# The last batch's last FFN tile moved behind the weighted sums, with its output put together gate last

### What is the reference?

```python
xn = layernorm(x)                                   # over the last axis
q, k, v = (gelu(xn @ W1 + b1) @ W2 + b2 for each)   # 256 -> 256 -> 256
scores = tril(q @ k.T) / sqrt(256 * 512)
o = scores @ v
s = (o - mean(o)) * rsqrt(var(o) + 1e-5) * ln_w + ln_b
h = relu(xn @ quantised(W1).T + b1)                 # 256 -> 1024, weights in {-1, 0, 1}
g = silu(h @ quantised(W2).T + b2)                  # 1024 -> 256
out = x + s * g
```

### What does the change do?

In the last batch alone:

- TensorE multiplies the FFN output of tile 3 behind the weighted sums and not ahead of them. For this its last batch is taken out of the hardware loop and stands as code of its own.
- GpSimd no longer makes `ln_w * g` of tiles 0 and 1, nor the offsets of tiles 2 and 3. It keeps the offset of tiles 0 and 1 and the two pows.
- VectorE makes `ln_w * g` of tiles 0 and 1, the offset of tile 2, and tile 3 as x + g * (o * rstd * ln_w + ln_b), in four operations behind the bias of the FFN, of which two need no silu.
- ScalarE's silu of tile 3 goes behind its mean squares of `o`.

```diff
--- before.py
+++ after.py
@@ -152,8 +152,10 @@
         z_hi_made, z_split = sem("z_hi_made"), sem("z_split")
         v_hi_made, v_split = sem("v_hi_made"), sem("v_split")
         s_hi_made, s_split = sem("s_hi_made"), sem("s_split")
-        silu_made, gw_made, last_gw_made, gb_part, gb_made = (
-            sem("silu_made"), sem("gw_made"), sem("last_gw_made"), sem("gb_part"), sem("gb_made"))
+        last_gb_made, s3_scaled, s3_made, s3_gated = (
+            sem("last_gb_made"), sem("s3_scaled"), sem("s3_made"), sem("s3_gated"))
+        silu_made, gw_made, last_gb_part, gb_part, gb_made = (
+            sem("silu_made"), sem("gw_made"), sem("last_gb_part"), sem("gb_part"), sem("gb_made"))
         v_shift_made, v_centred = sem("v_shift_made"), sem("v_centred")
         o_ms_made, o_var_made, o_rstd_made = sem("o_ms_made"), sem("o_var_made"), sem("o_rstd_made")
         out_made, stored = sem("out_made"), sem("stored")
@@ -304,18 +306,10 @@
                     nc.gpsimd.tensor_tensor(o_rstd[:, half], o_var[:, half], neg_half[:, half],
                                             ALU.pow).then_inc(o_rstd_made, 1)
 
-                if last:
-                    pool.wait_ge(silu_made, 2 * i + 1)
-                    nc.gpsimd.tensor_tensor(gw[:, 0:2], y[:, 0:2], row[:, ROW_LNW:ROW_LNW + 1].broadcast_to((P, 2, C)),
-                                            ALU.mult).then_inc(last_gw_made, 1)
-                    offset(0, 2, 1, (last_gw_made, 1))
-                    offset(2, 1, 2, (gw_made, 2 * i + 1))
-                    offset(3, 1, 3, (gw_made, 2 * i + 2))
-                    o_rstd_of(0)
-                else:
-                    offset(0, 2, 1, (gw_made, 2 * i + 1))
+                offset(0, 2, 1, (gw_made, 2 * i + 1))
+                if not last:
                     offset(2, 2, 2, (gw_made, 2 * i + 2))
-                    o_rstd_of(0)
+                o_rstd_of(0)
                 o_rstd_of(1)
 
             pool.wait_ge(rows_loaded, 16)
@@ -407,7 +401,6 @@
                     silu(2, 2, 3 * i + 3)
                 else:
                     silu(2, 1, 3 * i + 2)
-                    silu(3, 1, 3 * i + 3)
                 if first:
                     act.wait_ge(v_shift_made, CK + 1)
                 else:
@@ -422,6 +415,8 @@
                         act.wait_ge(o_ms_made, 4 * i + t + 1)
                         nc.scalar.activation(o_var[:, half], o_ms[:, half], ACT.Identity,
                                              bias=eps[:, 0:1]).then_inc(o_var_made, 1)
+                if last:
+                    silu(3, 1, 3 * i + 3)
 
             batch(0, first=True)
             with act.Fori(1, B - 1) as i:
@@ -625,8 +620,7 @@
                     s_scale(j)
                     s_lo(j - 1)
                 s_lo(TT - 1)
-                if not last:
-                    gate(0, 2, 1)
+                gate(0, 2, 1)
                 y_bias(AT_Y1, 2, 1, 3 * i + 2)
 
 
@@ -634,10 +628,7 @@
                 def weigh(t):
                     dve.wait_ge(o_summed, 4 * i + t + 1)
                     dve.wait_ge(o_ms_made, 4 * i + t + 1)
-                    if last and t < 2:
-                        dve.wait_ge(last_gw_made, 1)
-                    else:
-                        dve.wait_ge(gw_made, 2 * i + (t - 1 if last else 1 + t // 2))
+                    dve.wait_ge(gw_made, 2 * i + 1 + t // 2)
                     nc.vector.tensor_tensor(gw[:, t], bank[(AT_O + t) % BANKS][:, 0:C], gw[:, t],
                                             ALU.mult).then_inc(o_read, 1)
 
@@ -658,16 +649,32 @@
                     finish((0, 1), 1, 1)
                     finish((2, 3), 2, 2)
                 else:
+                    weigh(0)
                     gate(2, 1, 2)
-                    y_bias(AT_Y1 + 1, 3, 1, 3 * i + 3)
-                    weigh(0)
-                    gate(3, 1, 3)
                     weigh(1)
                     weigh(2)
+                    dve.wait_ge(gw_made, 2 * i + 2)
+                    nc.vector.tensor_tensor(y[:, 2], y[:, 2], row[:, ROW_LNB], ALU.mult).then_inc(last_gb_part, 1)
+                    dve.wait_ge(last_gb_part, 1)
+                    nc.vector.tensor_tensor(x_all[:, i, 2], x_all[:, i, 2], y[:, 2], ALU.add).then_inc(last_gb_made, 1)
                     finish((0, 1), 1, 1)
-                    weigh(3)
-                    finish((2,), 2, 2)
-                    finish((3,), 2, 3)
+
+                    dve.wait_ge(o_rstd_made, 2 * i + 2)
+                    dve.wait_ge(o_summed, 4 * i + TT)
+                    nc.vector.scalar_tensor_tensor(gw[:, 3], bank[(AT_O + 3) % BANKS][:, 0:C], o_rstd[:, 3:4],
+                                                   row[:, ROW_LNW], ALU.mult, ALU.mult).then_inc(s3_scaled, 1)
+                    y_bias(AT_Y1 + 1, 3, 1, 3 * i + 3)
+                    dve.wait_ge(s3_scaled, 1)
+                    nc.vector.tensor_tensor(gw[:, 3], gw[:, 3], row[:, ROW_LNB], ALU.add).then_inc(s3_made, 1)
+                    dve.wait_ge(last_gb_made, 1)
+                    dve.wait_ge(o_read, 4 * i + 3)
+                    nc.vector.scalar_tensor_tensor(x_all[:, i, 2], gw[:, 2], o_rstd[:, 2:3], x_all[:, i, 2],
+                                                   ALU.mult, ALU.add).then_inc(out_made, 1)
+                    dve.wait_ge(s3_made, 1)
+                    dve.wait_ge(silu_made, 2 * i + 3)
+                    nc.vector.tensor_tensor(gw[:, 3], gw[:, 3], y[:, 3], ALU.mult).then_inc(s3_gated, 1)
+                    dve.wait_ge(s3_gated, 1)
+                    nc.vector.tensor_tensor(x_all[:, i, 3], x_all[:, i, 3], gw[:, 3], ALU.add).then_inc(out_made, 1)
 
             batch(0, first=True)
             with dve.Fori(1, B - 1) as i:
@@ -745,7 +752,7 @@
                                           for part in ("lo", "hi") for f in range(FT)])
                 last.then_inc(y_summed, 1)
 
-            def batch(i, first=False):
+            def batch(i, first=False, last=False):
 
                 pe.wait_ge(xT_hi_made, 2 * i + 2)
                 for m in range(6):
@@ -807,7 +814,8 @@
                     split_product(dst[:, 0:S_COLS[j]], [(z[a][:, k, j * P:(j + 1) * P], g[b][:, k, j * P:T])
                                                         for a, b in FULL for k in range(CK)]).then_inc(s_summed, 1)
                 ffn_out(i, AT_Y1, (2,))
-                ffn_out(i, AT_Y1 + 1, (3,))
+                if not last:
+                    ffn_out(i, AT_Y1 + 1, (3,))
 
                 pe.wait_ge(v_split, i + 1)
                 for t in range(TT):
@@ -815,13 +823,16 @@
                     dst = claim(i, AT_O + t)
                     split_product(dst[:, 0:C], [(s[a][:, S_AT[j] + (t - j) * P:S_AT[j] + (t - j + 1) * P], v[b][:, j])
                                                 for a, b in FULL for j in range(t + 1)]).then_inc(o_summed, 1)
+                if last:
+                    ffn_out(i, AT_Y1 + 1, (3,))
 
             fold_weights()
             transpose_x0()
             fold_biases()
             batch(0, first=True)
-            with pe.Fori(1, B) as i:
+            with pe.Fori(1, B - 1) as i:
                 batch(i)
+            batch(B - 1, last=True)
 
 
 def kernel(**inputs):
```

### What did one profiled run look like?

The page is one execution under the profiler, slowest core; times in us unless marked ns, Lnnn a source line. Parts: engine busy times, 40 slices in busy tenths (PEclk is TensorE's granted clock), DMA queues, the critical chain, the costliest instruction groups (busy, mean ns, idle before and its releaser), DMA issues. The chain is left out here.

```text
span 320.7 us, 5784 instructions
## 1 busy us (share of the span) xinstructions
PE 308.6 (96%) x1850; PEld 274.2 (86%) x1850; DVE 240.6 (75%) x552; ACT 230.2 (72%) x424; POOL 133.6 (42%) x111
## 2 busy tenths in 40 slices
PE   7997899999999999999999999999999999999992
PEld 6875699879997899888998899888998799988992
DVE  3789967788759777797768887697777887586684
ACT  2999444998469963898549973799548984599433
POOL 2033734444281733426263542618245342700254
PEclk9997799999999999999999999999999999999997
DMA  7942530310005000320003200130003100010001
GB/s 243 372 163 95 179 133 0 131 68 0 3 2 175 20 0 0 131 66 0 0 0 131 65 0 0 65 132 0 0 0 131 66 0 0 1 65 1 0 0 65
DMA packets 15769, 20.07 MB, mean 63 GB/s; under 512 B 1936, under 2 KB 12688, under 8 KB 15760
## 3 DMA queue, kind: packets, MB, share of 16 engines
q1 hardware_dynamic: 15056, 19.04, 17.4%
q10 hardware_dynamic: 704, 0.93, 0.8%
HBM read 15.74 MB, written 4.22 MB: 62 GB/s over the span
## 5 line engine op out<-in xcount | busy, mean ns | idle before, releaser
L563 DVE TENSOR_TENSOR r_lo<-bank,r_hi 128x512 fp32r<-128x512 f32 x64 | 42.5, 688 | 17.0 <-ACT bank L385 17.0
L384 ACT ACTIVATE r_hi<-bank,col 128x512 fp32r<-128x512 f32 x64 | 48.6, 759 | 0.0
L385 ACT ACTIVATE bank<-bank,col 128x512 f32<-128x512 f32 x64 | 47.1, 736 | 0.0
L295 POOL TENSOR_TENSOR y<-y,row 128x512 f32<-128x512 f32 (+1 forms) x17 | 20.9, 1231 | 52.2 <-DVE gw L590 52.1
L708 PE MATMUL bank<-xT_lo,w1q 128*128 128x512 f32 x128 | 41.1, 402 | 0.0
L708 PE MATMUL bank<-xT_hi,w1q 128*128 128x512 f32 x128 | 41.0, 402 | 0.0
L288 POOL TENSOR_TENSOR v_lo<-v,v_hi 128x1024 fp32r<-128x1024 f32 x8 | 19.2, 2402 | 48.3 <-ACT v_hi L395 48.3
L279 POOL TENSOR_TENSOR y<-y,xn 128x512 f32<-128x512 f32 x14 | 23.3, 1665 | 37.1 <-DMA xn<-x_norm_rows 37.1
L708 PE MATMUL bank<-w2q,r_lo 128*128 128x256 f32 x256 | 35.8, 281 | 0.0
L399 ACT ACTIVATE y<-y 128x512 f32<-128x512 f32 (+1 forms) x17 | 10.3, 608 | 35.4 <-DVE y L581 35.4
L708 PE MATMUL bank<-w2q,r_hi 128*128 128x256 f32 x256 | 35.3, 279 | 0.0
(11 more groups left out here) (117 smaller groups left out, 701.4 us busy)
## 6 DMA issues: line engine op xcount, KB each, us to landing
out<-x_all SPq DMA_DIRECT2D x15, 256.0 KB, 2.4
x_all<-in_x SPq DMA_DIRECT2D x7, 512.0 KB, 3.6
y<-in_x_t SPq DMA_DIRECT2D x7, 512.0 KB, 3.3
xn<-x_norm_rows SPq DMA_DIRECT2D x7, 512.0 KB, 3.5
x_all<-in_w1t SPq DMA_DIRECT2D x1, 1024.0 KB, 7.3
x_all<-in_w2t SPq DMA_DIRECT2D x1, 1024.0 KB, 11.4
row<-in_rows ACTq DMA_DIRECT2D x1, 512.0 KB, 6.8
x_all<-in_x SPq DMA_DIRECT2D x1, 256.0 KB, 3.1
```

The lines of the kernel that those rows point to most:

```text
L295: nc.gpsimd.tensor_tensor(y[:, part], y[:, part], row[:, ROW_LNB:ROW_LNB + 1].broadcast_to((P, tiles, C)), ALU.mult).then_inc(gb_part, 1)
L384: nc.scalar.activation(r["hi"][:, f], pre[:], ACT.Relu, bias=b1)
L385: nc.scalar.activation(pre[:], pre[:], ACT.Relu, bias=b1).then_inc(f1_whole, 1)
L563: nc.vector.tensor_tensor(r["lo"][:, f], bank[(AT_F1 + f) % BANKS][:], r["hi"][:, f].bitcast(FP32), ALU.subtract).then_inc(r_split, 1)
```

### How fast was the old version?

| | |
|---|---|
| median of 3 runs | 322.7 us (322.67 to 324.15) |
| profiled execution, its own time | 322.39 us |
| its span in the profile | 320.7 us |
| TensorE matmuls busy | 308.6 us, 96% |
| VectorE busy | 240.6 us, 75% |
| ScalarE busy | 230.2 us, 72% |
| GpSimd busy | 133.6 us, 42% |
| mean granted TensorE clock | 0.984 |

### What did the forecast say?

The batch loop was taken as bound by TensorE (busy 96%), its end set by the tail behind the last matmul. A 2.2 us tail puts the last store near 317.1 instead of 318.48 us, 1.3 us saved: 321.4 us, from 320.6 to 322.8 us.

### Faster or slower?

The kernel needs nearly the same time, 0.4% less.

| | before | after |
|---|---|---|
| median of 9 runs each | 322.99 us (322.12 to 324.15) | 321.56 us (321.41 to 323.19) |
| profiled execution, its own time | 322.39 us | 323.19 us |
| its span | 320.7 us | 321.5 us |

The ratio of after to before is 0.996, with a 95% interval of 0.9942 to 0.9977: faster by 1.4 us at the median, by 0.7 to 1.9 us by the interval.

The account below looks back on a forecast made before the run.

Parts of the forecast that it names:

- TensorE neither stalls nor gains by the swap and the straight code: Last batch on TensorE: two blocks of work swapped, none added, so the last matmul still ends at about 314.9 us.
- The feared stall of 3 us: TensorE's straight-code last batch stalls some 3 us on fetching or a score half, giving 324.5 us; chance of slower 0.09.
- The low halves of the scores come earlier, and VectorE has room for the gate of tiles 0 and 1: Last batch: 128x512 takes 0.68 us instead of 1.52 us; VectorE fits the 0.69 us gate in the room gained.
- the GpSimd product beside the low halves goes away: Last batch: GpSimd no longer runs the product beside which a low half of the scores, 128x512, took 1.52 us.
- The tail behind the last matmul is 2.2 us: From last matmul to issue of the last store: 0.1 + 5 x 0.42 = 2.2 us, saving 1.3 us.
- a first wait of 0.1 us: Behind the last matmul, ahead of the bias of tile 3: about 0.1 us of waiting.
- five operations of 0.42 us: Behind TensorE: bias, silu, gate, final sum and VectorE's other two operations, partly under silu, counted as 5 x 0.42 us.
- VectorE to be nearly done with tiles 0 and 1 when TensorE ends: By 314.9 us both pows and the outputs of tiles 0 and 1 should nearly be done.

### Why was the prediction right, and which term of it was off?

The forecast was 321.4 us, within a range of 320.6 to 322.8 us; measured were 321.56 us, a ratio of 0.996 (0.9942 to 0.9977) to the kernel before. The direction and the size are right.

**The main cause.** The end of this kernel is set by what comes behind the last matmul. From that matmul's end to the issue of the last store it was 3.60 us before and is 2.73 us after. TensorE itself gained nothing: its last matmul ends 11.12 us behind the bias of tiles 0 and 1 in the old trace and 11.13 us behind it in the new one. The swap puts about 1.9 us of matmuls (the FFN's tile 3, up to 316.60 us) over the mean squares and the pows, and only bias, silu, gate and sum of one tile are left behind. The new way of putting tile 3 together, gate last, is the other half, and both are needed. With TensorE's old order put back and all else kept, the stretch from that bias to the last store rose from 13.86 to 15.27 us; with tile 3 put together gate first, and the matmuls still last, it rose to 15.09 us. The kernel before has 14.72 us. Either half without the other makes the stretch longer than before; together they gain 0.86 us. In the measured times neither of these two kernels can be told apart from the kernel before (ratios 1.0024, from 0.9988 to 1.0061, and 1.0013, from 0.9971 to 1.0054). The swap alone in the old kernel, with GpSimd's offsets as they were, was not run.

**TensorE neither stalls nor gains by the swap and the straight code: right.** The forecast had the last matmul end where it did. From the bias of one batch to that of the next it is 36.92 us in both kernels, and also with the straight code alone in the old kernel, whose stretch to the last store was 14.75 us against 14.72 us. The feared stall of 3 us was not there.

**The low halves of the scores come earlier, and VectorE has room for the gate of tiles 0 and 1: right.** 128x512 took 0.68 us in place of 1.52 us, the gate 0.68 us. The swap needs this: with the product of tiles 0 and 1 back on GpSimd the half took 1.51 us again, TensorE, whose weighted sums now come earlier, waited for the next one, and its last matmul ended 0.48 us later. But the tail behind it became shorter, so the stretch grew by only 0.14 us, in one execution each. The forecast said that the GpSimd product beside the low halves goes away. It moved: what ran beside them was the multiplication for the offset of tiles 0 and 1, and it now starts 6.39 us behind the bias that begins the stretch, in place of 2.80 us.

**The tail behind the last matmul is 2.2 us: too short by 0.5 us, the term that was mis-sized.** The forecast summed a first wait of 0.1 us and five operations of 0.42 us, taking VectorE to be nearly done with tiles 0 and 1 when TensorE ends. It was not: their finish ended at 317.05 us, 0.45 us behind the last matmul at 316.60 us, and the scaling of tile 3 followed it. The bias of tile 3 came at 317.36 us, so the term of 0.1 us was 0.76 us; the operations from the bias to the store took 1.97 us, less than the 2.1 us forecast. The tail was 2.73 us. The forecast saved 1.3 us there and the trace shows 0.86 us. One reason is contention: the gate of tile 2 took 1.44 us, where 0.42 us was reckoned, since GpSimd's addition of tiles 0 and 1 had started 0.12 us ahead of it. The Trainium skill, "SBUF — State Buffer", section "Who interferes with whom", says that a VectorE instruction with two SBUF inputs contends with a GpSimd instruction that reads SBUF, and that the one issued first has the shared port for its whole length. The trace agrees: the gate ended at 314.80 us, 0.28 us behind the end of GpSimd's addition at 314.52 us, and a weighing with one input in PSUM took 0.43 us while such an addition ran. I knew of such a case from the low halves and used it only where the change took it away, not where it put a new one. With GpSimd's offset left out the gate took 0.42 us, but the stretch fell by only 0.29 us, to 13.57 us, as VectorE then waited 0.59 us for the pow of tiles 2 and 3, which took 1.00 us beside VectorE's finish in place of 0.72 us. So 0.29 us of the miss is measured to come from this offset; by an estimate from the pow's rows it would be 0.57 us if the pow had kept its 0.72 us, which is about the whole miss. The order of VectorE's queue, in which an operation that needs the pow stands ahead of the bias, turns either delay into a late bias; another order was not run.

**The total met the forecast more closely than its parts.** The stretch fell by 0.86 us and the median by 1.43 us; the interval of the time, 0.7 to 1.9 us, holds 0.86 us. The other 0.57 us is not shown to come from the change, and to that extent the closeness of 321.4 to 321.56 us is luck. The time to the bias of the last batch differs by more from execution to execution: five kernels with the same TensorE program up to there reached it at 303.76, 304.14, 304.57, 305.46 and 305.47 us. All of this arises in the first 47 us; from the same bias of the first batch to that of the last it was 258.36 or 258.37 us in each. 1.0 us of it goes with the granted TensorE clock. From 34 to 40 us the two late traces, that of the new kernel among them, were granted 0.51 on average (nearly all at the lower level, 1.2 GHz), the other three 0.72, and from the end of TensorE's wait for the first batch's low half to the first bias it was 12.7 to 12.8 us in the two and 11.8 us in the three. That wait was 3.7 us in all five, so it is not what sets the late ones apart. In the nine timed executions of the new kernel, the two with a mean clock of 0.981 and 0.982 took 322.79 and 323.19 us, the others (0.985 to 0.991) 321.41 to 322.24 us. What decides the clock of an execution, and what makes the remaining 0.8 us of difference, stays open.

### What carries over to other kernels?

At the end of a kernel bound by TensorE, put last those matmuls whose result has the shortest way to the store, and then rearrange the formula so that all that does not need that result is done ahead of it; measure both together, as either alone made the end longer here. When you count the tail, count also whether the engine that does it is free: lay out its queue up to that point, with contention at the new overlaps that the move makes: work that is moved off one meeting of VectorE and GpSimd can bring about the next. When the effect is under 1 us and the start-up scatters by 1.7 us, compare traces from a mark just ahead of the change and not by their spans, and look at the granted clock of the start-up.

### What did the runs show of the hardware that was not expected?

- The same VectorE product of 128x256 took 0.42 us alone and 1.44 us when GpSimd's addition of 1.28 us had begun just before it; starting 0.10 us before the end of such an addition (with TensorE's order put back, at 313.52 us against an end at 313.62 us) it took 0.42 us.
- A pow of 128x2 on GpSimd took 0.72 us in the kernel after, and 1.00 us when it started beside VectorE's finish of two tiles (GpSimd's offset left out); with the product of tiles 0 and 1 back on GpSimd it took 0.95 us in the same place. So the small operation of GpSimd can take longer beside VectorE as well as VectorE's beside GpSimd; that the finish is the cause is read from the overlap and was not tested by itself.
- The same program was granted a different clock from execution to execution in its first 40 us: in the stretch from 10 to 20 us TensorE, busy all through, had 0.83 in the trace of the kernel after, with 0.50 (1.2 GHz) from 14 to 16 us, and 1.00 (2.4 GHz) in that of the kernel with its order put back.
